# Requesting the first half chunk of weights ahead of the first two channels of x

## The chip, the cores and the metric

One Trainium2 chip, eight cores, the same program on each. The time is device microseconds of the slowest core. The profile shows one execution, from its slowest core unless another is named.

## The reference

The input x is (2, 8, 256, 256) in fp32. Four residual layers follow each other, each on the group-normalised x (4 groups, so two channels share their statistics):

```python
x = x + L0(_gn(x))    # per channel: gelu(x @ w1 + b1) @ w2 + b2, 256 -> 1024 -> 256
x = x + L1(_gn(x))    # 3x3 convolution over 8 channels with binarised weights, edge padding
x = x + L2(_gn(x))    # as L0
x = x + L3(_gn(x))    # as L0, with the exact gelu
```

## The kernel before

Each core takes one of the two images and owns one pair of channels (one group of the normalisation). It computes L0 for all eight channels of its image, because the convolution needs them, and then the convolution, L2 and L3 for its own two. So there are twelve passes E (8 of L0, 2 of L2, 2 of L3). A pass has four units j; a unit is 256 of the 1024 hidden features. For each unit TensorE forms the hidden features (`g1`, L950) and then their product with w2 (`g2`, L978), which runs two or three units behind. Every fp32 operand is split into a high part (the value rounded to fp32r) and a low part (the rest), and each product is made of three: high x high, low weights x high, high weights x low. A row of the trace such as "G<-Xh,W1l" is one of the three, in four matmuls.

Weights come in chunks of 512 KB, four for each pass (two of w1, two of w2), into a ring of five buffers `RAWW`. ScalarE writes the high part (`w_hi`, L463), VectorE the low part (`w_lo`, L681). A buffer is loaded again when its low part is done: SyncE waits for that in `load_chunk` (L294) and issues its loads in one fixed order. The fourth chunk is GpSimd's (L424, L426). The very first chunk is loaded and split in two halves: the first half, signalled on `raw_first`, is all that unit 0 needs. ScalarE splits it in `first_chunk_hi` (L550) and VectorE in `first_chunk_lo` (L795). The piece of one partition is 2 x 256 columns of 4 bytes, so a half chunk moves in runs of 1 KB, and a channel of x in runs of 2 KB.

The first pass needs the mean of its two channels. VectorE takes statistics of each (`sums_of_x`, L593), aggregates them (L608), TensorE averages over the partitions (L904), VectorE forms the negated mean `NEG` (L615), and ScalarE writes the centred and rounded x, `Xh` (`x_hi`, L477). The variance goes another way: L619, TensorE L910, VectorE adds epsilon (L625), GpSimd takes the power -0.5 (L365), which the first gelu, and GpSimd's normalisation of the second channel (L390, L394, L400), wait for. The orders written out by hand at the start are

- ScalarE: high part of the first half chunk, `x_hi(0)`, high part of the second half, chunks 1 and 2
- VectorE: statistics, aggregate, mean, low part of the first half chunk, epsilon, low part of x, low part of the second half, chunks 1 and 2
- TensorE: ten matmuls that only keep it busy, mean, two more such, variance, then units 0, 1, 2 ...

While the first loads are under way TensorE has nothing else to do. SyncE's start is

```python
for e in range(2):
    sp.dma_start(XT[:, e], x[:, e]).then_inc(x_in[e], 16)
for i, landed in enumerate((raw_first, raw_in[0])):
    sp.dma_start(by_chunk(RAWW[:, 0])[:, :, units(i)], ...).then_inc(landed, 16)
load_chunk(1)
```

followed by the biases, chunks 2 to 4, the next pair of x, and the ring.

Of the kernel before, what the change touches and what calls it, by code (L numbers as in the profile page):

```python
# [113 lines left out]
def build(nc, x, w, b1, b2, b2own, cw_band, cw_edge, cw_own, cb_own, edge_pairs, out):  # L114
    with ExitStack() as ctx:
        def sb(name, shape, dt=F32):
            return ctx.enter_context(nc.sbuf_tensor(name, shape, dt))
# [4 lines left out]
        def sem(name):  # L122
            return ctx.enter_context(nc.semaphore(name))
# [3 lines left out]
        RAWW = sb("RAWW", [PART, RAW, WCOLS])  # L127
# [69 lines left out]
        raw_in = [sem(f"raw_in{i}") for i in range(RAW)]  # L197
        raw_first, whi_first, wlo_first = sem("raw_first"), sem("whi_first"), sem("wlo_first")
# [30 lines left out]
        def chunk_no(E, k):  # L229
            return CHUNKS * E + k  # L230
# [5 lines left out]
        def wait_low(eng, q):  # L236
            if q == POOL_CHUNK:
                eng.wait_ge(wlo_pool, 1)
            else:
                eng.wait_ge(wlo, q + 1 - (q > POOL_CHUNK))  # L240
# [16 lines left out]
        def by_chunk(t):  # L257

            return t.rearrange("p (c h) -> p c h", c=DC)

        def units(i):

            return slice(TPU * PART * i, TPU * PART * (i + 1))
# [21 lines left out]
        @block.sync  # L285
        def _(sp):
            def load_chunk(q):
                if q >= RAW:
                    wait_low(sp, q - RAW)
                before, k = divmod(q - RAW, CHUNKS)  # L290
                if before in UNSCALED and k < 2:
                    sp.wait_ge(w1_added, 2 * UNSCALED.index(before) + k + 1)
                E, k = divmod(q, CHUNKS)
                sp.dma_start(RAWW[:, q % RAW], w[E, k]).then_inc(raw_in[q % RAW], 16)  # L294

            def move_edges(g):

                sp.wait_ge(pads, 2 * (g + 1))
                for side, here, rows, there in (
                        (0, slice(1, BLKS), slice(HALF - 1, PART, HALF), slice(0, BLKS - 1)),  # L300
                        (1, slice(0, BLKS - 1), slice(0, PART, HALF), slice(1, BLKS)),
                        (0, slice(0, 1), slice(0, PART, HALF), slice(0, 1)),
                        (1, slice(BLKS - 1, BLKS), slice(HALF - 1, PART, HALF), slice(BLKS - 1, BLKS))):
                    first = side * (EROWS // SIDES) + 2 * g
                    sp.dma_start(EOR[first:first + 2, here], P1[rows, g, there]).then_inc(edge_in[g], 16)

            def load_edge_weights():
                sp.wait_ge(evicted, 2 * edge_places)
                sp.dma_start(EDGER, cw_edge).then_inc(edge_weights_in, 16)

            def load_pair(g):
                sp.dma_start(XT[:, 2 * g:2 * g + 2], x[:, 2 * g:2 * g + 2]).then_inc(x_in[g + 1], 16)

            for e in range(2):
                sp.dma_start(XT[:, e], x[:, e]).then_inc(x_in[e], 16)

            for i, landed in enumerate((raw_first, raw_in[0])):
                sp.dma_start(by_chunk(RAWW[:, 0])[:, :, units(i)], by_chunk(w[0, 0])[:, :, units(i)]
                             ).then_inc(landed, 16)
            load_chunk(1)  # L320
            sp.dma_start(BT1[:], b1).then_inc(b1_in, 16)
            load_chunk(2)
            load_chunk(3)
            load_chunk(4)
            load_pair(1)
            for dst, src in ((BT2, b2), (BT2P, b2own)):
                sp.dma_start(dst[:], src).then_inc(bias_in, 16)
            bands_after = {chunk_no(2, 0): 0, chunk_no(2, 2): 1, chunk_no(3, 0): 2}
            edges_after = {chunk_no(2 * g + 5, 1): g for g in range(PAIRS - 1)}
            for q in range(RAW, CHUNKS * PASSES):  # L330
                load_chunk(q)
                if q in (chunk_no(1, 2), chunk_no(3, 1)):
                    load_pair(2 if q == chunk_no(1, 2) else 3)
                if q in bands_after:
                    i = bands_after[q]
                    at = slice(band_cols // BAND_DMAS * i, band_cols // BAND_DMAS * (i + 1))
                    sp.dma_start(BANDR[:, at], cw_band[:, at]).then_inc(band_in[i], 16)
                if q == chunk_no(2, 3):
                    for dst, src in ((CWO, cw_own), (CBO, cb_own), (of_row, edge_pairs)):
                        sp.dma_start(dst[:], src).then_inc(own_in, 16)  # L340
                if q == chunk_no(4, 3):
                    load_edge_weights()
                if q in edges_after:
                    move_edges(edges_after[q])
                if q == chunk_no(L2[1], 3):
                    move_edges(OWN)
            sp.wait_ge(evicted, 2 * (L3[0] + 1))
            sp.dma_start(out[0], XT[:, 2]).then_inc(out_st, 16)
            for c in range(DC):
                sp.wait_ge(evicted, 2 * L3[1] + c + 1)  # L350
                sp.dma_start(out[1, :, c], XT[:, 3, c]).then_inc(out_st, 16)
            sp.wait_ge(out_st, 16 * (1 + DC))
# [792 lines left out]
```

## Time and profile before

| | us |
|---|---|
| median of 2 runs | 184.18 (183.38 to 184.99) |
| the profiled execution, its time | 185.43 |
| its span on the slowest core (core 7) | 183.6 |
| spans of all cores | 179.7 to 183.6 |
| TensorE busy on core 7 | 171.1 (93%) |
| VectorE, ScalarE, GpSimd busy | 149.8, 131.2, 101.7 |
| moved by DMA | 30.09 MB, mean 164 GB/s |

The span runs from the first to the last instruction of a core; the time also holds what lies around it. A row of the timeline shows the start, the duration, the engine and line, what was written from what, and in brackets how long the engine had been idle and what ended that. Where a row is merged from several instructions of a kind, the duration is that of all of them.

### The profile page before, as it was taken

The numbers are of one execution on the slowest core, as the hardware profiler recorded it, in microseconds if no ns is written. First come the engines' busy times: TensorE is split into PE (matmuls) and PEld (weight loads), VectorE is DVE, ScalarE is ACT, GpSimd is POOL, SyncE is SP. The second block draws the span as 40 slices with busy tenths as digits, with TensorE's granted clock in tenths as the row PEclk, the third lists the DMA queues.
The fourth block names the chain that finished last, engine by engine and source line by source line (L and its number), as shares of the span: only waits on it lengthen the run. The fifth ranks groups of instructions, "written<-read, shape, count | busy, mean of one in ns | idle before, by whom it ended". The sixth has DMA issues, their size and how long they took to land.

```text
span 183.6 us, 3538 instructions; the slowest of 8 cores (179.7 to 183.6 us)
## 1 busy us (share of the span) xinstructions
PE 171.1 (93%) x1308; PEld 164.5 (90%) x1308; DVE 149.8 (82%) x228; ACT 131.2 (71%) x222; POOL 101.7 (55%) x79
## 2 busy tenths in 40 slices
PE   7789799799999699999999899999999999989994
PEld 7678699699999599999999899877999999979993
DVE  1565677998999978989999999788579999689541
ACT  3359369889879468979896789445159979498830
POOL 3268842999609999329999080010049920299500
PEclk9979999999999879999999999999999999999999
DMA  5898999999450965365463637330006661300011
GB/s 155 207 321 173 339 303 322 325 362 299 138 183 12 286 257 176 142 160 190 122 220 120 218 125 235 115 122 0 0 0 226 205 195 69 113 1 4 0 57 57
DMA packets 9793, 30.09 MB, mean 164 GB/s; under 512 B 1632, under 2 KB 2544, under 8 KB 9776
## 3 DMA queue, kind: packets, MB, share of 16 engines
q1 hardware_dynamic: 9776, 29.86, 51.5%
q8 instruction: 10, 0.16, 0.3%
q14 instruction: 7, 0.06, 0.1%
HBM read 29.27 MB, written 0.52 MB: 162 GB/s over the span
## 4 chain that ended last, share of the span: by engine, by line
PE 35%; POOL 20%; issue 19%; DVE 13%; DMA 6%; SPq 4%; ACT 1%; POOLq 0%; DVEq 0%; ACTq 0%
PE ACC L978 12%; PE G L950 7%; PE CONV L993 6%; DMA BT2P<-b2own 6%; POOL XT L375 5%; PE CONV L950 5%; DVE W1l L681 4%; POOL P L441 3%; DVE Hl L685 3%; POOL RS L365 3%; POOL Xl L400 2%; POOL Xh L394 2%; POOL XN L390 2%; POOL W1C L410 2%; SPq L294 2%
## 5 line engine op out<-in xcount | busy, mean ns | idle before, releaser
L685 DVE TENSOR_TENSOR Hl<-HR,Hh 128x512 fp32r<-128x512 f32 x48 | 39.1, 820 | 4.8 <-ACT Hh L511 4.8
L365 POOL TENSOR_TENSOR RS<-VE,half 128x1 f32<-128x1 f32 (+1 forms) x8 | 8.6, 1075 | 57.7 <-DVE VE L625 57.7
L681 DVE TENSOR_TENSOR W1l<-RAWW,W1h 128x1024 fp32r<-128x1024 f32 x23 | 33.5, 1459 | 4.6 <-ACT W1h L463 4.3
L375 POOL TENSOR_SCALAR XT<-XT,BT 128x256 f32<-128x256 f32 x20 | 32.0, 1609 | 0.7 <-DMA BT2P<-b2own 0.7
L978 PE MATMUL ACC<-Hh,W2h 128*128 128x256 f32 x184 | 30.7, 286 | 1.7 <-ACT Hh L511 1.7
L978 PE MATMUL ACC<-Hl,W2h 128*128 128x256 f32 x184 | 31.2, 289 | 0.2
L511 ACT ACTIVATE Hh<-HR 128x512 fp32r<-128x512 f32 x48 | 30.2, 628 | 1.5 <-PE STAT L978 0.6
L681 DVE TENSOR_TENSOR W2l<-RAWW,W2h 128x1024 fp32r<-128x1024 f32 x23 | 28.5, 1240 | 3.2 <-ACT W2h L463 3.1
L978 PE MATMUL ACC<-Hh,W2l 128*128 128x256 f32 x184 | 30.5, 285 | 0.0
L978 PEld LDWEIGHTS ACC<-Hh,W2h 128*128 128x128 f32 x184 | 25.9, 192 | 2.0 <-issue 1.5
L463 ACT ACTIVATE W1h<-RAWW 128x1024 fp32r<-128x1024 f32 x23 | 24.1, 1054 | 4.7 <-DMA RAWW<-w 4.7
L978 PEld LDWEIGHTS ACC<-Hl,W2h 128*128 128x128 f32 x184 | 25.8, 192 | 0.9 <-DVE Hl L685 0.8
L978 PEld LDWEIGHTS ACC<-Hh,W2l 128*128 128x128 f32 x184 | 25.9, 192 | 0.0
L463 ACT ACTIVATE W2h<-RAWW 128x1024 fp32r<-128x1024 f32 x23 | 24.0, 1054 | 2.3 <-DMA RAWW<-w 2.3
L504 ACT ACTIVATE HR<-G,BT 128x256 f32<-128x256 f32 x36 | 15.0, 470 | 11.0 <-PE G L950 8.6
L950 PE MATMUL G<-Xh,W1h 128*128 128x256 f32 x96 | 16.8, 299 | 2.1 <-POOL Xh L394 1.4
L504 ACT ACTIVATE HR<-CONV,BT 128x256 f32<-128x256 f32 x36 | 15.1, 471 | 4.6 <-DVE Hl L685 2.6
L950 PE MATMUL G<-Xl,W1h 128*128 128x256 f32 x96 | 16.5, 296 | 1.8 <-POOL Xl L400 1.8
L950 PE MATMUL G<-Xh,W1l 128*128 128x256 f32 x96 | 16.5, 296 | 1.0 <-DVE W1l L681 1.0
L950 PE MATMUL CONV<-Xh,W1l 128*128 128x256 f32 x96 | 15.4, 283 | 0.7 <-DVE W1l L681 0.7
L950 PEld LDWEIGHTS G<-Xh,W1h 128*128 128x128 f32 x96 | 13.7, 199 | 2.5 <-issue 1.2
L950 PEld LDWEIGHTS G<-Xl,W1h 128*128 128x128 f32 x96 | 13.7, 197 | 2.2 <-POOL Xl L400 2.2
(97 smaller groups left out, 304.0 us busy)
## 6 DMA issues: line engine op xcount, KB each, us to landing
RAWW<-w SPq DMA_DIRECT2D x47, 512.0 KB, 4.6
XT<-x SPq DMA_DIRECT2D x3, 512.0 KB, 11.2
P<-cw_band SPq DMA_DIRECT2D x3, 512.0 KB, 12.0
XT<-x SPq DMA_DIRECT2D x2, 256.0 KB, 3.4
RAWW<-w SPq DMA_DIRECT2D x2, 256.0 KB, 5.6
XT<-cw_edge SPq DMA_DIRECT2D x1, 288.0 KB, 4.2
out<-XT SPq DMA_DIRECT2D x1, 256.0 KB, 2.1
out<-XT SPq DMA_DIRECT2D x2, 128.0 KB, 1.7
```

The costliest lines, as they stand in the source:

```text
L294: sp.dma_start(RAWW[:, q % RAW], w[E, k]).then_inc(raw_in[q % RAW], 16)
L365: nc.gpsimd.tensor_tensor(RS[:, s], VE[:, s], half[:, s], ALU.pow).then_inc(rs_done, 1)
L375: nc.gpsimd.tensor_scalar(at, at, BT2[:, E, c:c + 1], None, ALU.add).then_inc(biased, 1)
L441: nc.gpsimd.tensor_scalar(at, at, BT2P[:, blk:blk + 1], None, ALU.add).then_inc(biased, 1)
L463: nc.scalar.activation(dst, src, ACT.Copy).then_inc(whi, 1)
L504: nc.scalar.activation(HR[:, u % 2, own], FIRST[u % BANKS][:, own], f, bias=bias[:, t:t + 1], scale=scale).then_inc(gelu_done, 1)
L511: nc.scalar.activation(Hh[:, u % RING], HR[:, u % 2], ACT.Copy).then_inc(hhi, 1)
L681: nc.vector.tensor_tensor(dst, src, high.bitcast(F32), ALU.subtract).then_inc(wlo, 1)
L685: nc.vector.tensor_tensor(Hl[:, u % RING], HR[:, u % 2], Hh[:, u % RING].bitcast(F32), ALU.subtract).then_inc(hlo, 1)
L950: ins = nc.tensor.matmul(FIRST[u % BANKS][:, N * i:N * (i + 1)], w[:, par, c, col], xx[:, par, c], start=k == 0 and i == 0 and c == 0, sto ...
L978: ins = nc.tensor.matmul(product_of(E, m), w[:, par, TPU * j + i, m * PART:(m + 1) * PART], high[:, u % RING, N * i:N * (i + 1)], start=j ...
L993: nc.tensor.matmul(CONV[parity][:], BAND[:, parity, g, kh], blocks_of(CV[:, g, part], parity)[:, :, kh:kh + N], start=g == 0 and part == 0 ...
```

## The change

SyncE requests the first half chunk of weights before the two channels of x, in the same queue. The second half chunk and all later requests keep their places. No other engine's code, no wait and no buffer is changed.

```diff
+            def load_units(i, landed):
+                sp.dma_start(by_chunk(RAWW[:, 0])[:, :, units(i)], by_chunk(w[0, 0])[:, :, units(i)]
+                             ).then_inc(landed, 16)
+
+            load_units(0, raw_first)
             for e in range(2):
                 sp.dma_start(XT[:, e], x[:, e]).then_inc(x_in[e], 16)
-
-            for i, landed in enumerate((raw_first, raw_in[0])):
-                sp.dma_start(by_chunk(RAWW[:, 0])[:, :, units(i)], by_chunk(w[0, 0])[:, :, units(i)]
-                             ).then_inc(landed, 16)
+            load_units(1, raw_in[0])
             load_chunk(1)
```

## Rows read from the trace of the kernel before

**Rows 1.** The page: TensorE's busy time, and the low part of the activations.

```profile
PE 171.1 (93%) x1308; PEld 164.5 (90%) x1308; DVE 149.8 (82%) x228; ACT 131.2 (71%) x222; POOL 101.7 (55%) x79
...
L685 DVE TENSOR_TENSOR Hl<-HR,Hh 128x512 fp32r<-128x512 f32 x48 | 39.1, 820 | 4.8 <-ACT Hh L511 4.8
```

**Rows 2.** The cores: span and mean granted clock.

```profile
core 1: 182.5 us, clock 0.972
...
core 7: 183.6 us, clock 0.981
```

**Rows 3.** Timeline of core 7: SyncE's first requests (start, duration of both).

```profile
0.73 0.87 SPq L315 DMA_DIRECT2D XT<-x  x2
...
1.64 1.32 SPq L318 DMA_DIRECT2D RAWW<-w  x2
```

**Rows 4.** Timeline of core 7: the start of the first pass.

```profile
4.88 0.69 DVE L593 BATCH_NORM_STATS2 BN<-XT 128x6 f32<-128x512 f32 x1 [0.38 <-DMA XT<-x]
...
6.37 0.15 DVE L615 TENSOR_SCALAR NEG<-STAT 128x1 f32<-128x1 f32 x1
6.47 0.63 ACT L550 ACTIVATE W1h<-RAWW 128x512 fp32r<-128x512 f32 x1 [4.25 <-DMA RAWW<-w]
...
7.86 0.84 PE L950 MATMUL G<-Xh,W1h 128*128 128x256 f32 x4 [0.72 <-ACT Xh L477]
7.98 1.00 POOL L365 TENSOR_TENSOR RS<-VE,half 128x1 f32<-128x1 f32 x1 [5.93 <-DVE VE L625]
...
9.35 1.05 PE L950 MATMUL G<-Xl,W1h 128*128 128x256 f32 x4
```

**Rows 5.** Windows of core 7: five engines' busy time, clock, DMA share, GB/s.

```profile
5.00:6.00 1.00, 0.50 (x5) 0.31 (x4) 0.79 (x2) 0.00 (x0) 0.00 (x0) 1.00 0.93 104
...
9.00:10.00 1.00, 1.00 (x7) 1.00 (x7) 0.56 (x1) 0.41 (x1) 0.83 (x2) 0.50 0.87 273
```

**Rows 6.** Timeline of core 6: the start of the first pass.

```profile
3.68 1.53 DVE L593 BATCH_NORM_STATS2 BN<-XT 128x6 f32<-128x512 f32 x2 [3.68 <-DMA XT<-x]
...
7.44 0.63 ACT L550 ACTIVATE W1h<-RAWW 128x512 fp32r<-128x512 f32 x1 [5.22 <-DMA RAWW<-w]
...
8.83 1.20 PE L950 MATMUL G<-Xh,W1h 128*128 128x256 f32 x4 [2.05 <-ACT Xh L477]
```

**Rows 7.** Timeline of core 1: the start of the first pass, and its first hole.

```profile
7.32 0.69 DVE L593 BATCH_NORM_STATS2 BN<-XT 128x6 f32<-128x512 f32 x1 [2.55 <-DMA XT<-x]
...
8.65 0.63 ACT L550 ACTIVATE W1h<-RAWW 128x512 fp32r<-128x512 f32 x1 [6.43 <-DMA RAWW<-w]
...
9.00 0.15 DVE L615 TENSOR_SCALAR NEG<-STAT 128x1 f32<-128x1 f32 x1
...
10.12 1.19 PE L950 MATMUL G<-Xh,W1h 128*128 128x256 f32 x4
...
10.45 1.02 POOL L365 TENSOR_TENSOR RS<-VE,half 128x1 f32<-128x1 f32 x1 [8.41 <-DVE VE L625]
...
18.30 2.86 DVE L685 TENSOR_TENSOR Hl<-HR,Hh 128x512 fp32r<-128x512 f32 x1
...
21.21 0.74 PE L978 MATMUL ACC<-Hl,W2h 128*128 128x256 f32 x4 [0.81 <-DVE Hl L685]
```

**Rows 8.** Timelines: TensorE's wait near 58 us, core 6, then core 1.

```profile
56.93 0.72 PE L950 MATMUL G<-Xh,W1h 128*128 128x256 f32 x4 [0.98 <-POOL Xh L394]
...
59.55 0.72 PE L950 MATMUL G<-Xh,W1h 128*128 128x256 f32 x4 [1.00 <-POOL Xh L394]
```

**Rows 9.** Timeline of core 7: what waits for landings after that.

```profile
13.68 0.73 PE L950 MATMUL CONV<-Xh,W1l 128*128 128x256 f32 x4 [0.75 <-DVE W1l L681]
...
14.15 1.50 POOL L424 CAST W2h<-RAWW 128x1024 fp32r<-128x1024 f32 x1 [1.61 <-DMA RAWW<-w]
...
21.34 1.06 ACT L463 ACTIVATE W1h<-RAWW 128x1024 fp32r<-128x1024 f32 x1 [2.86 <-DMA RAWW<-w]
...
23.07 0.71 PE L978 MATMUL ACC<-Hh,W2h 128*128 128x256 f32 x4 [1.38 <-ACT Hh L511]
```

## The prediction

> **What bounds the kernel now.** I read the page first, then the cores, then the timeline of the first 25 us on three cores. TensorE is busy for 93% of the span [rows 1], so almost any time by which its stream starts later, and that no later wait swallows, arrives at the end. The cores are unequal: 183.6 us on core 7, which sets the time, 182.5 on core 1 [rows 2]. The execution took 185.43 us, 1.83 more than core 7's span. The two timed runs (183.38 and 184.99, median 184.18) therefore correspond to slowest spans of about 181.55 and 183.16, one below core 1's, one near core 7's.
>
> The change touches only the first loads. SyncE issues the two channels of x from 0.73 us, 0.87 us for both, and the two half chunks of weights from 1.64 us, 1.32 us for both [rows 3]. On core 7 [rows 4] the second channel of x has landed at 4.88 (VectorE starts its statistics), the negated mean starts at 6.37, the first half chunk lands at 6.47 (ScalarE starts its high part, and rounds the centred x next), the first product of the network starts at 7.86. So the weights come last: landing to first product is 7.86 - 6.47 = 1.39 us. Core 6 [rows 6] has x early (statistics of both channels from 3.68 on) and the half chunk at 7.44, first product at 8.83: 1.39 again, with the mean long ready. Here x really waits for weights, and the swap seems to offer something. Core 1 [rows 7] shows what happens when x is late instead: x lands at 7.32, the mean starts at 9.00, the first product at 10.12, 2.80 us after x. The chain behind x (statistics, aggregation, a matmul over partitions, the mean, the rounding) is twice as long as the one behind the weights (one rounding of 0.63 us, then x's rounding).
>
> **The change part by part.**
>
> *The transfer that is moved.* It is one DMA of 256 KB in 1 KB pieces; issuing it costs 1.32 / 2 = 0.66 us of SyncE [rows 3], so both channels of x are requested 0.66 us later than before, and everything from the second half chunk on is requested when it was. No semaphore, buffer or wait changes, and nothing is added.
>
> *When it all lands.* The three transfers are the same bytes in the same queue. Between 5 and 6 us core 7's DMA engines were 0.93 busy and moved only 104 GB/s [rows 5], so the queue was working, not waiting for requests. The last of the three then lands about when the last of the three landed before, whichever it is: 6.47 on core 7, 7.44 on core 6, 8.65 on core 1 [rows 4, 6, 7]. The bound from below for x's second channel is its old landing plus 0.66: 4.88 + 0.66 = 5.54 on core 7. I take the upper end, because x is now behind the very transfer that arrived last, and because a queue at 0.93 doesn't make up a transfer. The Trainium skill's HBM Reference (Specifications) says that the two cores that share a stack get some 358 GB/s each; by that 768 KB would take an estimated 2.2 us. By it the queue would have room and x would lose only its later request, which is rival C; the trace disagrees on core 7, where 104 GB/s is far under that share.
>
> *First product.* Before: last landing + 1.39. After: last landing, which is now x, + 2.61 to 2.80. The lower value is core 7's steps up to the mean (6.37 - 4.88 = 1.49) plus core 1's from the mean to the product (10.12 - 9.00 = 1.12); the upper is core 1 as it stands [rows 4, 7]. The high and low parts of the first weights now finish under that chain and save nothing: on core 7 they were only 0.63 us ahead of it. Cost: 1.22 to 1.41 us later on each core whose weights came last.
>
> *GpSimd.* It waits for the variance. Its first reciprocal root starts 3.13 us after x lands on core 1 (10.45 - 7.32, [rows 7]), and started 7.98 - 6.47 = 1.51 us after the weights on core 7, because VectorE's low part of the weights stood ahead of the epsilon [rows 4]. So GpSimd runs 1.62 us later. On core 7 it idled 1.61 us before the fourth chunk at 14.15 [rows 9], which takes it all. On the other cores its chain runs 1.62 us later beside a TensorE that is 1.2 us later, which only D below turns into a price.
>
> *SyncE behind it.* The sixth chunk waits for the low part of the second half chunk. That may come some tenths later, but the transfers ahead of it still fill the queue: on core 7 ScalarE waited for that chunk until 21.34, idle 2.86 us [rows 9]. Cost nothing.
>
> *What passes on.* On core 7, 1.22 to 1.41 us meet two holes of TensorE: 0.75 at 13.68 (low part of the second chunk, tied to its landing) and 1.38 at 23.07 (behind the ScalarE wait for the DMA) [rows 9]. They make 2.13 us, so core 7 loses about 0 to 0.2. Cores 1 and 6 show no such hole tied to a landing: core 1's only one before 25 us is 0.81 at 21.21, behind a VectorE operation that took 2.86 us, not behind a DMA [rows 7]. Between these two cores the first product differs by 10.12 - 8.83 = 1.29 us, and at the wait for normalised x near 58 us they stand at 56.93 and 59.55, 2.62 apart [rows 8]: the late start isn't recovered. So these cores pay the full 1.2 to 1.4 us. Core 1 would end at 182.5 + 1.25 = 183.75, just past core 7.
>
> **The sum.** In an execution whose slowest core was starved by the DMA, as the profiled one, the time rises by 0.1 to 0.3 (183.6 to 183.75), to about 185.6. In one without such a core it rises by 1.25. The timed runs before hold one of each kind by their spans, so I average: (0.2 + 1.25) / 2 = 0.7, and 184.18 + 0.7 = 184.9 us.
>
> **Rivals.**
>
> *A, the forecast:* the start shifts by about 1.2 and mostly arrives at the end. 184.9, own range 184.2 to 185.8. 0.50.
>
> *B, no effect:* the 16 engines finish these transfers so unevenly that the order decides little, or the starved core's holes swallow the shift in every run. For it: core 1 had x only at 7.32 and weights at 8.65, against 3.68 and 7.44 on core 6, so landings scatter more than the shift. Against: the chains behind the landings are fixed. 184.2. 0.22.
>
> *C, faster, the other side:* the slow stretch belongs to the moved transfer and runs out before x is needed, so x lands soon after it. On core 6 x's second channel was there by about 4.4 (3.68 and one statistics of 0.7). If it lands 0.66 later, at 5.1, the first product can start at 5.1 + 2.7 = 7.8, where it was 8.83: 1.0 us earlier, 183.1. It decides where x's second channel lands more than 1.22 us before the old landing of the weights. For it: the wide gap on core 6; against: core 7, where the gap between x and weights was only 1.6 us, and any delay of x beyond 0.4 loses. 0.14.
>
> *D, a collision:* VectorE's low part of the first activations took 2.86 us on core 1 beside GpSimd's low part of the fourth chunk [rows 7], where the group's mean is 0.82 [rows 1]. GpSimd moves by 1.62 and TensorE by 1.2, so one more such operation can fall beside it: + 2.04, and with the shift 184.18 + 3.2 = 187.4. To pass 2% (3.7 us) it would need a second. For it: TensorE runs behind that operation at 21.21. Against: both already meet it once. 0.07, of which 0.03 above 2%.
>
> *E, a longer stretch at the low clock:* core 7's granted clock was 0.50 (1.2 GHz) at 9 to 10 us [rows 5], after TensorE had done only its warming and two small matmuls. The warming ends at the same time as ever and the mean's matmul now comes later, so the engine stands idle longer ahead of the network. A group of four matmuls took 1.05 us there (9.35, [rows 4]) against 0.73 at 13.68 [rows 9]. If three more groups run so, 3 x 0.32 = 1.0 us comes on top of the shift: 184.9 + 1.0 = 185.9. Against: the low stretch begins before the third group of matmuls in the trace anyway. The Trainium skill's TensorE: Matmul & The Clock Gate (Part 1) holds that the throttled state is the default and that activity releases it; by that rule this case gets the more likely the longer the idle time, while the trace shows that the price is mostly paid already. 0.07.
>
> **Range and chances.** The low end is C's 183.1, the high end reaches over A and E to within 0.4 of D: 187.0. A, B, C and E lie inside, D just outside, and misjudged sizes may add as much again: under 2 in 10. About 2% (3.7 us) is what a measurement of this kernel can tell from no change. Slower by over 2%, above 187.9: D's 0.03 and 0.01 of E, 0.04. Faster by over 2%, under 180.5: C can't give that much, 0.02. Within: 0.94.
>
> **What would show it.** After: ScalarE rounds the first weights at 4 to 6 us instead of 6.5 to 8.4; the second statistics of x start at 6.5 to 8.6; the first product 2.6 to 2.8 us after them; GpSimd's first root 3.1 after them. On cores 1 to 6 the wait near 58 us comes about 1.2 later than before; on a core starved by the DMA the hole at 23 us shrinks. It is wrong if x's second channel lands within a microsecond of its old landing (C), or if first products come later and the end doesn't (B).

## The result, and the profile after

| | before | after |
|---|---|---|
| median of all runs | 184.97 us (42 runs) | 185.64 us (43 runs) |
| ratio to before | | 1.0045, 95% interval 1.0026 to 1.0063 |
| profiled execution, slowest span | 183.6 (core 7) | 184.0 (core 0) |
| mean of the eight spans in it | 181.33 | 182.14 |

So the change costs 0.83 us (0.0045 x 184.97; interval 0.5 to 1.2), within 2%. In the last three experiments below, 21 of 22 executions (3 of 17 of the kernel before beside them) had cores at a granted clock near 0.82 and took 195 to 199 us, so of these three only landings and first products are read, not times, nor the ratio of 1.072 (1.0648 to 1.0792) that experiment 10 has on record.

The cores after, span and mean granted clock:

```profile
core 0: 184.0 us, clock 0.981
core 1: 181.8 us, clock 0.971
core 2: 179.7 us, clock 0.989
core 3: 183.4 us, clock 0.981
core 4: 181.8 us, clock 0.971
core 5: 181.6 us, clock 0.990
core 6: 183.4 us, clock 0.980
core 7: 181.4 us, clock 0.989
```

Each even core and the odd one behind it form a pair. The two members stand apart by 2.2, 3.7, 0.2 and 2.0 us. That alone says little, as in the trace of before they stand apart by 0.8, 1.1, 2.0 and 3.5. But the four cores that now start the network late (0, 3, 5, 6) end 1.9 us behind the four others on the mean, and in experiments 1 and 2 such cores end 2.1 and 1.0 us behind. The split is visible in the first 12 us. The timeline of core 1 after (lines after the change are two higher than before):

```profile
0.73 0.70 SPq L315 DMA_DIRECT2D RAWW<-w  x1
...
1.49 1.03 SPq L320 DMA_DIRECT2D XT<-x  x2
2.56 0.57 SPq L315 DMA_DIRECT2D RAWW<-w  x1
...
3.82 0.63 ACT L552 ACTIVATE W1h<-RAWW 128x512 fp32r<-128x512 f32 x1 [1.60 <-DMA RAWW<-w]
...
6.88 0.69 DVE L595 BATCH_NORM_STATS2 BN<-XT 128x6 f32<-128x512 f32 x1 [0.62 <-DMA XT<-x]
...
8.57 0.15 DVE L617 TENSOR_SCALAR NEG<-STAT 128x1 f32<-128x1 f32 x1
...
9.68 1.20 PE L952 MATMUL G<-Xh,W1h 128*128 128x256 f32 x4
...
10.02 1.02 POOL L367 TENSOR_TENSOR RS<-VE,half 128x1 f32<-128x1 f32 x1 [7.97 <-DVE VE L627]
```

And of core 0 after, its pair:

```profile
4.88 0.63 ACT L552 ACTIVATE W1h<-RAWW 128x512 fp32r<-128x512 f32 x1 [2.66 <-DMA RAWW<-w]
...
9.06 0.69 DVE L595 BATCH_NORM_STATS2 BN<-XT 128x6 f32<-128x512 f32 x1 [0.63 <-DMA XT<-x]
...
10.75 0.15 DVE L617 TENSOR_SCALAR NEG<-STAT 128x1 f32<-128x1 f32 x1
...
11.87 1.20 PE L952 MATMUL G<-Xh,W1h 128*128 128x256 f32 x4
...
12.20 1.02 POOL L367 TENSOR_TENSOR RS<-VE,half 128x1 f32<-128x1 f32 x1 [10.16 <-DVE VE L627]
```

These rows answer to [rows 3, 4, 7]. The weights are there at 3.8 and 4.9 us where core 7 had them at 6.47, and x's second channel is last: at 6.88 on one core and 9.06 on the other. From there to the first product both take the same: 9.68 - 6.88 = 2.80 and 11.87 - 9.06 = 2.81, and to GpSimd's first root 3.14 on both. Means over the eight cores of the profiled execution, read from such rows:

| | before | after |
|---|---|---|
| last of the three landings | 7.98 | 7.86 |
| first product | 9.45 | 10.64 |
| GpSimd's first root | 9.63 | 10.93 |
| the mean over partitions near 100 us | 99.28 | 100.16 |
| span | 181.33 | 182.14 |

The start loses 1.19 us, of which 0.88 is left near 100 us and 0.81 at the end. This compares one execution of each kernel.

Where the four late cores (0, 3, 5, 6) lose further is the hole of TensorE near 37 us. The timeline of core 0 after, TensorE and then GpSimd ahead of it:

```profile
37.91 0.72 PE L952 MATMUL G<-Xh,W1h 128*128 128x256 f32 x4 [2.97 <-POOL Xh L396]
```

```profile
23.45 8.97 POOL L377 TENSOR_SCALAR XT<-XT,BT 128x256 f32<-128x256 f32 x4
32.39 0.57 POOL L367 TENSOR_TENSOR RS<-VE,half 128x1 f32<-128x1 f32 x1
33.13 2.32 POOL L392 TENSOR_SCALAR XN<-XT,NEG,RS 128x512 f32<-128x512 f32 x1 [0.17 <-issue]
35.45 2.32 POOL L396 TENSOR_SCALAR Xh<-XT,NEG,RS 128x512 fp32r<-128x512 f32 x1
```

GpSimd goes from adding biases (four in 8.97 us) straight to the second root, and TensorE waits for its x. The four late cores have holes of 2.97, 1.16, 2.28 and 2.29 us there, the early ones 0.23 or less. In the trace of before the largest two holes there were 0.92 us each (cores 0 and 7). Only core 5 gets it back: it alone has no wait between 58 and 65 us, where the early cores wait 0.9 to 1.0 us twice and cores 0, 3 and 6 wait 1.6 to 1.8 in all. What goes with the hole is the start of GpSimd's second root: 31.83 to 32.39 on the late cores, 30.77 and 31.11 on the two of before with 0.92, and 30.15 at most on all others of both traces, where no hole there is over 0.30 us.

### The profile page after: what moved, and what is told of

The parts are those of the page before. It is cut to its first block, busy times and chain, and to the rows that moved or that the text cites. A ratio compares the mean times of both kernels' runs of the same rounds, so it can differ in the third digit from the quotient of the medians.

```text
span 184.0 us, 3538 instructions; the slowest of 8 cores (179.7 to 184.0 us)
## 1 busy us (share of the span) xinstructions
PE 169.1 (92%) x1308; PEld 163.6 (89%) x1308; DVE 149.0 (81%) x228; ACT 131.3 (71%) x222; POOL 108.9 (59%) x79
## 4 chain that ended last, share of the span: by engine, by line
PE 34%; DVE 17%; POOL 14%; issue 14%; ACT 2%; DVEq 0%; POOLq 0%; ACTq 0%
PE ACC L980 12%; PE G L952 7%; PE CONV L995 6%; PE CONV L952 5%; DVE Hl L687 4%; DVE W1l L683 4%; POOL P L443 3%; POOL Xh L396 2%; DVE P L706 2%; DVE W2l L683 2%; POOL Xl L402 2%; POOL W1C L412 2%; POOL RS L367 2%; POOL XN L392 2%; PE STAT L980 2%
## 5 line engine op out<-in xcount | busy, mean ns | idle before, releaser
L687 DVE TENSOR_TENSOR Hl<-HR,Hh 128x512 fp32r<-128x512 f32 x48 | 37.8, 793 | 5.9 <-ACT Hh L513 5.8
L367 POOL TENSOR_TENSOR RS<-VE,half 128x1 f32<-128x1 f32 (+1 forms) x8 | 7.7, 963 | 52.4 <-DVE VE L627 52.4
L683 DVE TENSOR_TENSOR W1l<-RAWW,W1h 128x1024 fp32r<-128x1024 f32 x23 | 34.6, 1508 | 0.6 <-ACT W1h L465 0.3
L377 POOL TENSOR_SCALAR XT<-XT,BT 128x256 f32<-128x256 f32 x20 | 34.7, 1744 | 0.0
L980 PE MATMUL ACC<-Hl,W2h 128*128 128x256 f32 x184 | 30.4, 284 | 0.4 <-DVE Hl L687 0.4
L980 PE MATMUL ACC<-Hh,W2l 128*128 128x256 f32 x184 | 30.0, 282 | 0.0
L980 PE MATMUL ACC<-Hh,W2h 128*128 128x256 f32 x184 | 30.0, 282 | 0.0
L980 PEld LDWEIGHTS ACC<-Hh,W2l 128*128 128x128 f32 x184 | 25.4, 188 | 0.0
L980 PEld LDWEIGHTS ACC<-Hh,W2h 128*128 128x128 f32 x184 | 25.4, 188 | 0.0
L952 PE MATMUL CONV<-Xh,W1h 128*128 128x256 f32 x96 | 15.7, 285 | 0.0
```

Of the source, the lines that this page charges most:

```text
L367: nc.gpsimd.tensor_tensor(RS[:, s], VE[:, s], half[:, s], ALU.pow).then_inc(rs_done, 1)
L377: nc.gpsimd.tensor_scalar(at, at, BT2[:, E, c:c + 1], None, ALU.add).then_inc(biased, 1)
L683: nc.vector.tensor_tensor(dst, src, high.bitcast(F32), ALU.subtract).then_inc(wlo, 1)
L687: nc.vector.tensor_tensor(Hl[:, u % RING], HR[:, u % 2], Hh[:, u % RING].bitcast(F32), ALU.subtract).then_inc(hlo, 1)
L952: ins = nc.tensor.matmul(FIRST[u % BANKS][:, N * i:N * (i + 1)], w[:, par, c, col], xx[:, par, c], start=k == 0 and i == 0 and c == 0, sto ...
L980: ins = nc.tensor.matmul(product_of(E, m), w[:, par, TPU * j + i, m * PART:(m + 1) * PART], high[:, u % RING, N * i:N * (i + 1)], start=j ...
```

## The experiments

Theory A: the last of the three landings stays where it is, the chain behind x is longer than the one behind the weights, and most of the later start reaches the end. Theory B: the landings scatter and the order decides nothing. Landings and first products below are means over the eight cores of one profiled execution.

**1. The changed kernel again.** No edit.

> The changed kernel once more, beside the runs that follow. Theory A (the chain behind x is longer by 1.2 us, the last landing stays): first product about 1.2 us later than before on the mean of the cores, the time 0.5 to 1.1 us above before. Theory B (the landings scatter and the order decides nothing): within 0.3 us of before.

Measured: 1.0117 (1.0052 to 1.0183), six runs. Last landing 7.99, first product 10.69. In time that is + 2.2 us (1.0 to 3.4), where theory A had 0.5 to 1.1 and B 0.3 at most. B falls, and A holds in its landings and in the sign. The interval is wide and its middle lies above A's range; its lower part meets the one of the 43 runs, on which I rely for the size. The pairs split again: x's second channel landed at 6.97 and 9.38 on cores 0 and 1, 9.31 and 6.45 on 2 and 3, 6.52 and 9.23 on 4 and 5, 6.86 and 9.23 on 6 and 7.

**2. Weights between the two channels of x.** The edit is against the changed kernel.

```diff
-            load_units(0, raw_first)
-            for e in range(2):
-                sp.dma_start(XT[:, e], x[:, e]).then_inc(x_in[e], 16)
+            sp.dma_start(XT[:, 0], x[:, 0]).then_inc(x_in[0], 16)
+            load_units(0, raw_first)
+            sp.dma_start(XT[:, 1], x[:, 1]).then_inc(x_in[1], 16)
```

> The half chunk of weights is requested between the two channels of x. Theory A: the second channel of x is still the last of the three to land, so the first product and the time are those of the changed kernel: + 0.8 us, + 0.5 to 1.1. If instead it is the 0.66 us of later request of x that costs, both channels of which move in the changed kernel: the second channel is requested just as late here, so the same again; if the first channel's landing matters, it would be less, + 0.3. Theory B: no change.

Measured: 1.0071 (1.0036 to 1.0107), or + 1.3 us (0.7 to 2.0). The middle lies above the 0.5 to 1.1 that A expected, the interval reaches into it. It is enough that one channel of x comes last. But here the last landing came at 9.02, at least 0.7 us later than in any other kernel with the same 768 KB in one queue, and the first product at 11.79, 2.34 later than before. Of these 2.34 us, 1.3 arrived, 0.6 of them. Why the landing was later is open.

**3. x rounded ahead of the weights' high part, requests as before.**

```diff
-            first_chunk_hi(0, raw_first, whi_first)
             x_hi(0)
+            first_chunk_hi(0, raw_first, whi_first)
```

> Requests as before; ScalarE rounds the centred x ahead of the high part of the first half chunk of weights. Under theory A what counts is the chain behind the last landing: where weights come last (six of eight cores in the trace of before), x's rounding is done by then and the chain shrinks from 1.39 us to about 0.86: first product 0.5 us earlier, the time 0.3 to 0.5 us below before. On a core where x comes last it costs nothing or up to 0.3. Theory B: no change.

Measured: 0.9985 (0.9950 to 1.0021): no change that can be told from none, 0.3 us lower if anything. The start did what it should. Timeline of core 1 of this kernel:

```profile
6.51 0.72 ACT L477 ACTIVATE Xh<-XT,NEG 128x512 fp32r<-128x512 f32 x1 [4.29 <-DVE NEG L615]
8.34 0.63 ACT L550 ACTIVATE W1h<-RAWW 128x512 fp32r<-128x512 f32 x1 [1.10 <-DMA RAWW<-w]
...
9.02 0.93 PEld L950 LDWEIGHTS G<-Xh,W1h 128*128 128x128 f32 x4 [2.07 <-ACT W1h L550]
9.02 1.22 PE L950 MATMUL G<-Xh,W1h 128*128 128x256 f32 x4 [1.99 <-ACT W1h L550]
...
9.85 1.00 POOL L365 TENSOR_TENSOR RS<-VE,half 128x1 f32<-128x1 f32 x1 [7.80 <-DVE VE L625]
```

Landing to first product is 0.68 us, half of the 1.39 of [rows 4]. The same number of transfers ahead, a shorter chain behind the last: that is theory A's other half. GpSimd's root still comes 1.51 us after the landing.

**4. The start delayed with no transfer changed, both chains.** ScalarE writes the high part of the first half chunk four times.

```diff
                 act.wait_ge(landed, 16)
+                for r in range(3 if i == 0 else 0):
+                    nc.scalar.activation(W1h[:, 0, :, units(i)], by_chunk(RAWW[:, 0])[:, :, units(i)], ACT.Copy
+                                         ).then_inc(late, 1)
+                    act.wait_ge(late, r + 1)
```

> Requests as before; ScalarE writes the high part of the first half chunk four times, each after the one before, so that the rounding of x, the first product, the low part of the weights and GpSimd's first root all come some 2.0 to 2.3 us later, with no transfer changed. If a later start passes to the end as theory A has it (1.2 gives 0.7 to 0.8, two thirds), the time rises by 1.3 to 2.3 us. If later holes swallow it: under 0.7.

Measured: 1.0119 (1.0054 to 1.0183). Landing to first product 11.64 - 8.27 = 3.37 us, so the delay was 1.98 us, and 0.0119 x 185.35 = 2.2 us arrived (1.0 to 3.4). A later start alone, without any change of the order of requests, costs time. The interval is too wide for the share: 0.5 to 1.7 of the delay. The mean of the eight spans, over the same executions, rose by 1.45 us (181.28 to 182.73), 0.7 of it.

**5. The first product delayed, GpSimd's first root not.**

```diff
+                    for r in range(3):
+                        nc.scalar.activation(Xh[:, E % 2], XT[:, E], ACT.Identity, bias=NEG[:, col:col + 1]
+                                             ).then_inc(late, 1)
+                        act.wait_ge(late, r + 1)
                     nc.scalar.activation(Xh[:, E % 2], XT[:, E], ACT.Identity, bias=NEG[:, col:col + 1]
                                          ).then_inc(xhi, 1)
```

> Requests as before; ScalarE rounds the centred x four times, each after the one before: the first product comes some 2.2 us later, GpSimd's first root stays where it was. If TensorE's own stream carries a late start to the end, the time rises as in the run that delayed both (+ 1.7, of a delay of 2.0). If GpSimd's chain (normalising the second channel, the fourth chunk) carries it, no more than + 0.5.

**6. Only GpSimd's first root delayed.**

```diff
+                for r in range(2 if J == 0 else 0):
+                    nc.gpsimd.tensor_tensor(RS[:, s], VE[:, s], half[:, s], ALU.pow).then_inc(late, 1)
+                    pool.wait_ge(late, r + 1)
                 nc.gpsimd.tensor_tensor(RS[:, s], VE[:, s], half[:, s], ALU.pow).then_inc(rs_done, 1)
```

> Requests as before; GpSimd takes its first root three times, one after the other: its chain, and the first gelu, come some 2.1 us later, the first product stays. If TensorE's stream carries a late start: under + 0.5, since the first gelu is needed only after the third unit. If GpSimd's chain carries it: + 1 to + 1.7.

Measured: 1.0074 (1.0044 to 1.0104) with the product late, 1.0010 (0.9983 to 1.0038) with the root late. Timeline of core 0 of experiment 5:

```profile
9.20 0.63 ACT L555 ACTIVATE W1h<-RAWW 128x512 fp32r<-128x512 f32 x1 [6.99 <-DMA RAWW<-w]
9.74 2.21 ACT L479 ACTIVATE Xh<-XT,NEG 128x512 fp32r<-128x512 f32 x3
10.71 0.57 POOL L366 TENSOR_TENSOR RS<-VE,half 128x1 f32<-128x1 f32 x1 [8.66 <-DVE VE L630]
11.98 0.72 ACT L482 ACTIVATE Xh<-XT,NEG 128x512 fp32r<-128x512 f32 x1
...
12.85 1.19 PE L955 MATMUL G<-Xh,W1h 128*128 128x256 f32 x4 [5.45 <-ACT Xh L482]
...
13.70 1.04 POOL L391 TENSOR_SCALAR XN<-XT,NEG,RS 128x512 f32<-128x512 f32 x1 [2.41 <-DVE Xl L676]
```

The root keeps its 1.51 us behind the landing while the product comes 3.65 behind it, 2.26 more than 1.39. Of these 2.26 us, 0.0074 x 185.01 = 1.37 arrived (0.8 to 1.9), about 0.6 of the delay (0.36 to 0.85). But the product wasn't delayed alone. ScalarE's later work stands behind the extra rounding, and VectorE's low part of x waits for it. GpSimd's normalisation waits for that low part in turn (`pool.wait_ge(xlo, E)` in `norm`): it starts at 12.77 on the mean of the cores, 10.82 before and 12.14 after the change. So experiment 5 delays nearly everything behind the root, much as experiment 4 did. What separates the two paths is experiment 6: there the normalisation starts at 12.94, later than in 5, with the first product at 9.70, and that costs 0.2 us (- 0.3 to 0.7); the mean of the eight spans rose by 0.40 us, in experiment 5 by 1.40. GpSimd's chain therefore carries little. The rest, TensorE's stream with the work of ScalarE and VectorE that feeds it, carries the start to the end, and 1.19 x 0.6 = 0.7 of the 0.83 measured is accounted for by it; which of the three engines matters wasn't separated. GpSimd's delay did make the holes near 37 us, on two cores. TensorE, then GpSimd, of core 1 of experiment 6:

```profile
36.28 0.72 PE L954 MATMUL G<-Xh,W1h 128*128 128x256 f32 x4 [2.33 <-POOL Xh L398]
```

```profile
22.48 8.80 POOL L379 TENSOR_SCALAR XT<-XT,BT 128x256 f32<-128x256 f32 x4
31.25 0.56 POOL L369 TENSOR_TENSOR RS<-VE,half 128x1 f32<-128x1 f32 x1
```

It is the pattern of core 0 after. That core nevertheless ended at 180.9 us, among the early ones: the hole at 36 us is followed by none near 58, where the others wait 1.0 and 0.9 us. So a GpSimd that is late makes the hole, and on this core most of it is given back.

**7. The first chunk requested whole, behind x.**

```diff
-            for i, landed in enumerate((raw_first, raw_in[0])):
-                sp.dma_start(by_chunk(RAWW[:, 0])[:, :, units(i)], by_chunk(w[0, 0])[:, :, units(i)]
-                             ).then_inc(landed, 16)
+            load_chunk(0)
```

with `first_chunk_hi(0, raw_in[0], whi_first)` on ScalarE.

> The first chunk of weights is requested whole, after x, so that it moves in runs of 2 KB or more where the half chunk moved in runs of 1 KB. If the slow stretch before the half chunk's landing comes from its short runs (what rival C needed), the whole chunk lands about when the half did, near 8.0 us, or sooner, and the time stays or falls. If it comes from the two cores that share a memory, or from the time since the start, the landing is 0.7 to 1.5 us later than the half's and the time rises by 0.4 to 1.

Measured: 0.9973 (0.9940 to 1.0006), last landing 8.45. The whole chunk, twice the bytes, lands 0.1 to 0.5 us behind where the half did (7.98 to 8.32 in the kernels with the half last, but for the 7.67 of experiment 8). That is between the two expectations. In the trace of before the second half, with which the same 1 MB is complete, landed at 8.98 on the mean, so in one request of longer runs it came 0.5 us sooner. Whether the runs or the single request did that was not separated.

**8. TensorE kept busy up to the first product.**

```diff
             variance_over_partitions(0)
+            stay_busy(8)
```

> Requests as before; eight more matmuls that only keep TensorE busy, ahead of the first product. Theory E (idle time ahead of the first product costs a longer stretch at 1.2 GHz): the first two units run at 2.4 GHz in more of the cores, their 24 matmuls take 2.9 us instead of 5.1, and the time falls by 0.5 to 1.5 us. If the stretch at the low clock doesn't hang on this idle time, or is hidden behind the landing of the second chunk: no change, or + 0.3 where they delay the first product.

Measured: 0.9988 (0.9962 to 1.0014), no change. Timeline of core 1 of this kernel, then core 3's windows (columns as in [rows 5]):

```profile
7.60 3.44 PE L893 MATMUL WARM<-ones_mean 128*128 128x128 f32 x16
...
10.80 0.72 PE L950 MATMUL G<-Xh,W1h 128*128 128x256 f32 x4
11.36 0.63 PE L950 MATMUL G<-Xh,W1l 128*128 128x256 f32 x4
```

```profile
8.00:9.00 1.00, 1.00 (x6) 1.00 (x6) 0.41 (x1) 1.00 (x2) 0.00 (x0) 1.00 0.98 345
10.00:11.00 1.00, 1.00 (x9) 1.00 (x8) 0.62 (x2) 0.98 (x1) 0.82 (x2) 1.00 0.96 328
```

The clock stayed at 1.00 (2.4 GHz) through the first products, and a group of four took 0.63 us where [rows 4] has 1.05. The Trainium skill's TensorE: Matmul & The Clock Gate (Part 1) says that the throttled state is the default and that activity releases it; the trace agrees. The time didn't change, but two things are in that. On this core the warming itself held the first product until 10.80, 4.37 us behind the landing of the weights at 6.43; on the mean of the cores the first product came at 10.39, 0.94 later than before, though the landing was 0.31 earlier. And the first 24 matmuls took 3.19 us on the mean, 4.80 before, so that the 48th ended at 17.68, 17.57 before. So the low clock has a price of 1.6 us at the start, and these eight matmuls cost most of what they gave back. The expectation had 2.9 us instead of 5.1 for these 24, which is near, and a gain in time, which didn't come. Whether fewer would leave a gain was not tried.

**9. Experiments 3 and 7 together.**

> Two edits that each stood slightly below before: the first chunk of weights requested whole, after x, and x rounded ahead of the weights' high part. First product near the whole chunk's landing (8.4) plus 0.7 = 9.1 us, against 9.4 before, and the second unit has its weights at once. If the gains add up (- 0.6 and - 0.6): about 1.0 us below before. If they hide each other: 0.5 below.

Measured: 0.9979 (0.9950 to 1.0008), last landing 8.2, first product 8.93. The gains don't add up: the time is 0.4 us below before, and the interval still touches it. No kernel tried is clearly better than before.

**10. The whole chunk ahead of x.** The edit is against the changed kernel, and ScalarE waits for `raw_in[0]` as in experiment 7.

```diff
-            load_units(0, raw_first)
+            load_chunk(0)
             for e in range(2):
                 sp.dma_start(XT[:, e], x[:, e]).then_inc(x_in[e], 16)
-            load_units(1, raw_in[0])
```

> The whole first chunk requested ahead of both channels of x. Theory A: x lands last of 1 MB instead of 768 KB; the whole chunk cost 0.2 to 0.5 us of landing behind x, so x's second channel lands at 8.2 to 8.5 on the mean, first product at 11 to 11.3, the time 1 to 1.6 us above before. If the bytes ahead of x decide nothing, as in the changed kernel: + 0.8. The cores of a pair that shares a memory are expected to split in early and late ones, as in the changed kernel.

Last landing 8.45, as in experiment 7 where the same 1 MB ended with the weights; first product 11.21. Both are as theory A expected; the time that it expected is not read. The timelines of cores 0 and 1 of this kernel:

```profile
4.02 0.63 ACT L551 ACTIVATE W1h<-RAWW 128x512 fp32r<-128x512 f32 x1 [1.80 <-DMA RAWW<-w]
...
9.46 0.69 DVE L594 BATCH_NORM_STATS2 BN<-XT 128x6 f32<-128x512 f32 x1 [1.30 <-DMA XT<-x]
```

```profile
5.28 0.63 ACT L551 ACTIVATE W1h<-RAWW 128x512 fp32r<-128x512 f32 x1 [3.06 <-DMA RAWW<-w]
...
7.08 0.69 DVE L594 BATCH_NORM_STATS2 BN<-XT 128x6 f32<-128x512 f32 x1 [0.48 <-DMA XT<-x]
```

The pair splits by 2.4 us again. That the mean landing is the same in both orders is what theory A rests on.

**11. The first half chunk in ScalarE's own queue.** SyncE requests only the second half behind x.

```diff
+            act.dma_start(by_chunk(RAWW[:, 0])[:, :, units(0)], by_chunk(w[0, 0])[:, :, units(0)]
+                          ).then_inc(raw_first, 16)
             act.wait_ge(consts, 4)
```

> ScalarE requests the first half chunk in its own queue at 0.7 us, SyncE requests x first and the second half after it. If the landing of the last of the three hangs on the request (1.6 us before): it lands 0.5 to 0.9 us earlier and the time falls by up to 0.6. If it hangs on what the engines and the shared memory move: the last landing stays near 8.0, x may now be the last on some cores (2.8 us to the first product instead of 1.4), and the time is 0 to 0.8 us above before.

On core 6 of this kernel both queues issue at 0.73:

```profile
0.73 0.86 SPq L315 DMA_DIRECT2D XT<-x  x2
0.73 0.64 ACTq L552 DMA_DIRECT2D RAWW<-w  x1
...
7.50 0.63 ACT L549 ACTIVATE W1h<-RAWW 128x512 fp32r<-128x512 f32 x1 [4.60 <-DMA RAWW<-w]
7.87 0.69 DVE L594 BATCH_NORM_STATS2 BN<-XT 128x6 f32<-128x512 f32 x1 [3.51 <-DMA XT<-x]
```

The mean last landing was 8.57, 0.6 later than before and not earlier, and x was last on all eight cores: first product 11.38. An earlier request didn't bring the last landing forward.

**12. Both channels of x in one request, behind the weights.** The edit is against the changed kernel, and VectorE waits for `x_in[0]` with both channels.

```diff
-            for e in range(2):
-                sp.dma_start(XT[:, e], x[:, e]).then_inc(x_in[e], 16)
+            sp.dma_start(XT[:, 0:2], x[:, 0:2]).then_inc(x_in[0], 16)
```

> The changed kernel with both channels of x in one request of 512 KB (runs of 4 KB). If the bytes set x's landing: as the changed kernel, or 0.2 to 0.5 us later to the mean, since the first channel's statistics can no longer run ahead: + 0.8 to 1.3 us on before. If the number of runs or requests sets it: x lands up to 1 us earlier and the time is that of before.

Last landing 7.98, the same as before and after: neither fewer requests nor longer runs of x moved it. First product 11.38, 0.7 later than with two requests, since now both statistics stand behind the landing.

## Why the prediction was right, point by point

The forecast was 184.9 us from a median of 184.18, + 0.7; the measured change is + 0.83 and the median 185.64, inside the range.

- *When it all lands*, the upper end taken: right on the mean, 7.98 before, 7.86 and 7.99 after. Experiments 7 and 10 (8.45 and 8.45 for 1 MB in either order) and 12 (7.98) show it apart from the change. Rival C falls with it: x's second channel lands at 7.86, 2.3 us later than its old mean of 5.52, where C needed it 1.22 us ahead of the weights' old 7.98.
- *The transfer that is moved*: x was requested at 1.49, 0.76 us later than at 0.73, where the prediction had 0.66, and the second half 0.2 us later too. Neither shows in the last landing.
- *First product*, 1.22 to 1.41 us later on each core: close as a mean (1.19), wrong as "each core". On four cores it starts at 8.97 to 9.68, on their four partners at 11.58 to 12.02, where before all stood between 7.86 and 10.46. The chain behind x was sized right, 2.81 on the late core against 2.61 to 2.80; on cores 0 and 1 of before it decided already, though the weights landed later there. What the step left out is that the two cores of a pair no longer share the landing evenly.
- *GpSimd*, 1.62 us later: measured 1.30 on the mean, as the landing itself was 0.12 earlier and the x of cores 0 and 1 had been late before. "Only D turns into a price" was wrong in its mechanism: D's one slow operation of VectorE did not decide; instead GpSimd reached its second root late and opened holes of 1.16 to 2.97 us on the late cores, which only core 5 got back near 60 us. Experiment 6 shows that such a delay alone costs 0.2 us (- 0.3 to 0.7).
- *SyncE behind it*, "cost nothing": the request of the sixth chunk came 1.16 us later on the mean (11.00 to 12.16), not some tenths. No hole over 0.78 us before 30 us came of it, so the price holds as far as these traces show.
- *What passes on*: full on undisturbed cores, nearly nothing on a starved one. The whole was right, the parts were not: 0.81 of 1.19 us arrives on the mean of the spans. Experiment 5 gives about 0.6 of a delayed start, where the prediction had the whole of it on such cores. No core after was starved as core 7 was in [rows 9], and core 7 itself ended at 181.4.
- *The sum* averaged 0.2 and 1.25 over two kinds of executions. It met the size, but the two kinds weren't what stood behind it: it is a partial passing on of an uneven shift. That 0.7 came out of this average so near to 0.83 is luck; the sign and the 1.2 us at the start are not.
- *Rival B*: falls; 43 runs against 42 put the cost clear of zero. *Rival E*: falls for this change: the first 24 matmuls took 4.77 us after, 4.80 before, so the stretch at the low clock was paid in both. Holding the clock up shortens them to 3.19 but brought no net gain (experiment 8).
- *Rival D*: falls, and its mechanism went the other way. In the first 40 us before, VectorE's low part of the activations took 2.2 to 2.9 us once on each of five cores (0, 1, 2, 5 and 6); after, the longest on any core took 1.78.

## What to carry to other kernels

Of several transfers that one start needs, request the one with the longest chain of work behind it first; what counts is the last landing plus the chain behind whichever is last, and in this kernel reordering two requests left the last landing where it was. Shortening the chain behind the one that is last moved the first product forward by 0.5 us (experiment 3), but no gain in time was clear of noise. A microsecond at the start of this kernel, with TensorE busy at 93%, was worth 0.6 to 0.7 at the end (0.36 to 0.85 by the interval of experiment 5), not all and not nothing.

## What the runs showed that was not expected

- The last of the first transfers lands near 8 us in most orders: 7.98 for the order before (7.67 to 8.32 in its variants), 7.86 and 7.99 for the changed one, 7.98 with one request for x; 8.45 with 256 KB more; and not earlier with the request issued 0.9 us sooner in another queue (8.57). The exception is 9.02 with the weights between the two channels (experiment 2).
- With the weights ahead of x, one core of each pair (0 and 1, 2 and 3, 4 and 5, 6 and 7) gets x 1.0 to 2.9 us later than the other, in all five traces of such an order (after, experiments 1, 2, 10 and 12); which one changes. Between the partners of the kernels with x first and one queue the last landings differ by at most 1.4; in experiment 11, with the weights in a second queue, by 1.0 to 2.4. The Trainium skill's HBM Reference (Specifications) says that the two cores of a domain share its bandwidth. A split along pairs fits that, but no run here shows it to be the cause. Why the order of requests brings it out was not tried and stays open.
- GpSimd is slower where VectorE works beside it. One of its first four bias additions (128x256) took 0.91 to 0.93 us where VectorE was busy for at most 0.76 of it, and 1.9 to 2.5 us where VectorE was busy for 0.79 or more, on all cores before and after. That isn't what opens the hole near 37 us: the four together took 8.97 us on core 0 after, which has it, and 9.34 and 9.64 on cores 1 and 4, which have 0.23 at most there. These are readings of two traces, not tested by an experiment of their own.
